# One kernel's setup taken into the ordered lists of its five engine programs

### What is the reference?

```python
# layer 0: stencil, then two quantized linear layers with low-rank terms
du = zX*lap_x + zY*lap_y + zR*y*(1 - y)
def lin(x, W, b, A, B):
    scale = max(abs(W)) / 127
    Wq = clip(round(W/scale), -128, 127) * scale      # w + stop_gradient(wq - w)
    return x @ Wq.T + b + 2.0 * (x @ A.T) @ B.T
x = x + lin(gelu(lin(du, W_fc, ...)), W_proj, ...)
# layer 1: adapter chosen by language, layer norm, then attention + top-2 of 8 experts
h = layernorm(x + relu(x @ W1[lang] + b1[lang]) @ W2[lang] + b2[lang]) * gamma[lang] + beta[lang]
x = x + attention(h, 16 heads) + sum_e combine_e * (h @ W_experts[e] + b_experts[e])
```

### What does the change do?

- The setup's work is cut into units (AM, QZ, AR, TF, BT, LA, WF, HF, LF, LB, WT, HP, LP, HI in five, LR in five, WX in two) that have places of their own in the same lists, so that setup and step 0 are issued in one order.
- SyncE loads the small factors of the first linear layer, then its weight, then x, and only then the second weight.
- Of five elementwise passes over each weight in the quantization three are left: `q - w` and `+ w` are not done.
- Steps 0 to 3 and 12 to 15 get offsets by group of units. All places are new.
- TensorE gets twenty units WU, of four 128 x 128 products each, into a bank from which nobody reads them.
- GpSimd does one more reduction over partitions, of a column of the identity, ahead of the first. Its list for step 0 then reads: AR 0, SU, AR 1, MU, LS.
- SyncE reads back the parts of q and of k as two units, each behind its own writes.

```diff
+    **places("WU", [-33.41, -25.5, 3.22, 7.17, 8.72, 9.04, 10.88, 11.08, 11.15, 11.18, 11.64, 11.89, 12.58, 14.17, 14.33, 14.5, 16.8, 17.01, 27.97, 30.16]),
+    **places("TF", [-100.94, -44.5, -34.35]),
+    **places("LA", [-88.2, -61.01, -50.55, -33.65]),
+    **places("WF", [-51.52, -49.5, -47.62, -27.94]),
+    **places("LB", [-24.5, -24.04, -10.0, -2.19]),
+    **places("WT", [-21.8, -9.13, 0.47, 2.21]),
...
-    **places("HI", [1.45]),
...
+    **places("HI", [-0.71, -0.06, 0.92, 2.1, 2.69]),
...
+    **places("AR", [-2.91, 2.65]),
+    **places("SU", [2.1]),
+    **places("MU", [3.61]),
...
-    **places("RP", [25.82]),
...
+    **places("RP", [26.61, 27.4]),
...
+FIRST_ONLY = ("WU", "TF", "LA", "WF", "LB", "WT", "BT", "RT", "BC", "HF", "HP", "AM", "ZC", "QZ", "LF", "LP", "AR", "HI", "LR", "BX",
+              "WX", "SEL")
...
+SHIFT = {
+    "loads": {0: -3.78, 1: -3.54, 2: -6.8, 3: -0.59, 12: -3.63, 13: -5.43, 14: -4.23, 15: -3.88},
+    "stencil": {0: -0.75, 2: 0.17, 3: -0.31, 12: -0.35, 13: 0.03, 14: -0.04, 15: 0.05},
...
+    "heads": {0: -0.16, 1: 0.76, 2: 0.32, 3: -0.03, 12: 0.41, 13: -0.03, 14: -0.51, 15: -0.28},
...
+    "sums": {0: 1.44, 1: -0.14, 2: -0.26, 3: 0.48, 12: 0.66, 13: -1.45, 14: -0.74, 15: 16.35},
+}
+GROUP_OF = {kind: group for group, kinds in GROUPS.items() for kind in kinds}
+
+
+def place(at, s, u):
+
+    if u[0] in FIRST_ONLY:
+        return at[u]
+    return at[u] + SLOTS * s + SHIFT[GROUP_OF[u[0]]].get(s, 0.0)
+
+
+def order(at):
+
+    work = [(place(at, s, u), s, u) for u in at for s in range(STEPS) if s == 0 or u[0] not in FIRST_ONLY]
+    return [(s, u) for _, s, u in sorted(work)]
...
+            def read_parts(s, i):
                 if s == 0:
 
-                    sp.wait_ge(wex_ready, 2)
-                    sp.wait_ge(rest_split, 3)
+                    sp.wait_ge(wex_ready, 4)
+                    sp.wait_ge(qk_split, 2)
+                    sp.wait_ge(v_split, 1)
+                    sp.wait_ge(bex_split, 1)
                 wait(sp, pe_done["ST"], H * (s - 1))
-                sp.wait_ge(scr_written, 64 * (s + 1))
-                for i, (dst, part) in enumerate(((qs, Q_PART), (ks, K_PART))):
-                    for c, n in enumerate(part):
-                        sp.dma_start(dst[s % 2][16 * c:16 * c + 16, :].rearrange("d (e h) t -> d e (h t)", e=2),
-                                     scr[s % 2, i, n].rearrange("e (d h) t -> d e (h t)", d=HD))\
-                            .then_inc(qk_loaded[s % 2], 16)
+                sp.wait_ge(scr_written[i], 32 * (s + 1))
+                dst, part = ((qs, Q_PART), (ks, K_PART))[i]
+                for c, n in enumerate(part):
+                    sp.dma_start(dst[s % 2][16 * c:16 * c + 16, :].rearrange("d (e h) t -> d e (h t)", e=2),
+                                 scr[s % 2, i, n].rearrange("e (d h) t -> d e (h t)", d=HD))\
+                        .then_inc(qk_loaded[s % 2], 16)
 
             def store(s):
                 sp.wait_ge(att_added, NG * (s + 1))
                 sp.dma_start(out[s].rearrange("(t p) d -> p t d", p=P), acc[:, s % 2]).then_inc(stored[s % 2], 16)
 
+            sp.dma_start(b_fcn[:], a["L0_ffn_B_fc"].rearrange("(p c) r -> p c r", p=P)).then_inc(fc_loaded, 16)
+            sp.dma_start(a_fc[:], a["L0_ffn_A_fc"]).then_inc(fc_loaded, 16)
             sp.dma_start(wfc_n[:], a["L0_ffn_W_fc"].rearrange("(c p) d -> p c d", p=P)).then_inc(w_loaded[0], 16)
-            sp.dma_start(b_fcn[:], a["L0_ffn_B_fc"].rearrange("(c p) r -> p c r", p=P)).then_inc(lora_loaded, 16)
-            sp.dma_start(b_pjn[:], a["L0_ffn_B_proj"].rearrange("(c p) r -> p c r", p=P)).then_inc(lora_loaded, 16)
-            sp.dma_start(wpj_n[:], a["L0_ffn_W_proj"].rearrange("(c p) f -> p c f", p=P)).then_inc(w_loaded[1], 16)
-            sp.dma_start(a_fc[:], a["L0_ffn_A_fc"]).then_inc(lora_loaded, 16)
-            sp.dma_start(a_pj[:], a["L0_ffn_A_proj"]).then_inc(lora_loaded, 16)
-            sp.dma_start(bias_rows[0:8, :], a["L0_ffn_b_fc"].rearrange("(c p) -> c p", p=P)).then_inc(lora_loaded, 16)
-            sp.dma_start(qk_rows[:], a["L1_ffn_b_qkv"][0:2 * D].rearrange("(c p) -> c p", p=P)).then_inc(lora_loaded, 16)
             for i, n in enumerate(("condB_zX", "condB_zY", "condB_zR")):
                 sp.dma_start(z_all[:, i, :], a[n].partition_broadcast(P)).then_inc(z_loaded, 16)
             load_x(0)
+            sp.dma_start(wpj_n[:], a["L0_ffn_W_proj"].rearrange("(c p) f -> p c f", p=P)).then_inc(w_loaded[1], 16)
+            sp.dma_start(b_pjn[:], a["L0_ffn_B_proj"].rearrange("(p c) r -> p c r", p=P)).then_inc(pj_loaded, 16)
+            sp.dma_start(a_pj[:], a["L0_ffn_A_proj"]).then_inc(pj_loaded, 16)
+            sp.dma_start(bias_rows[0:8, :], a["L0_ffn_b_fc"].rearrange("(c p) -> c p", p=P)).then_inc(pj_loaded, 16)
+            sp.dma_start(qk_rows[:], a["L1_ffn_b_qkv"][0:2 * D].rearrange("(c p) -> c p", p=P)).then_inc(pj_loaded, 16)
             for dst, src in ((bpj_bc[:], a["L0_ffn_b_proj"]), (bv_bc[:, 0:D], a["L1_ffn_b_qkv"][2 * D:3 * D]),
                              (bv_bc[:, D:D + E], a["L1_ffn_b_gate"])):
                 sp.dma_start(dst, src.partition_broadcast(P)).then_inc(bias_loaded, 16)
             languages(0)
...
-            for i in range(2):
-                pool.wait_ge(amax_part, i + 1)
-                nc.gpsimd.partition_all_reduce(amax[:, 2 + i:3 + i], amax[:, i:i + 1], P,
-                                               bass.bass_isa.ReduceOp.max).then_inc(amax_all, 1)
-            pool.wait_ge(bias_loaded, 16 * 3)
+
+            nc.gpsimd.partition_all_reduce(amax[:, 4:5], ident[:, 0:1], P, bass.bass_isa.ReduceOp.max)
 
             def unit(s, kind, i):
                 xi = x[:, s % 2, :, 1:D + 1]
-                if kind == "SU":
+                if kind == "AR":
+                    pool.wait_ge(amax_part, i + 1)
+                    nc.gpsimd.partition_all_reduce(amax[:, 2 + i:3 + i], amax[:, i:i + 1], P,
+                                                   bass.bass_isa.ReduceOp.max).then_inc(amax_all, 1)
+                elif kind == "SU":
...
+            def setup(kind, i):
+                if kind == "WU":
+
+
+                    if i == 0:
+                        pe.wait_ge(bias_ready, 1)
+                        pe.wait_ge(bt_ready, 3)
+                    for j in range(4):
+                        mm(banks[4][:, j * P:(j + 1) * P], ident[:], ident[:])
...
+                elif kind == "WF":
+                    half, c = divmod(i, DC)
+                    pe.wait_ge(eff_ready, 1)
+                    for j in range(4):
+                        f = 4 * half + j
+                        ins = mm(o[:, j * P:(j + 1) * P], tq1[:, f * D + c * P:f * D + (c + 1) * P], ident[:], False, j == 3)
+                    ins.then_inc(fc_done, 1)
...
+                if kind in FIRST_ONLY:
+                    return setup(kind, i)
...
+                    if i < DC:
+                        act.wait_ge(qkv_loaded, 32)
+                        nc.scalar.activation(wqk_h[:, i, 0:D].rearrange("p (m d h) -> p m d h", h=8, d=HD),
+                                             by_depth(wqkv_n[:, i, 0:D]), ACT.Copy, scale=0.25)
+                        nc.scalar.activation(wqk_h[:, i, D:2 * D].rearrange("p (m d h) -> p m d h", h=8, d=HD),
+                                             by_depth(wqkv_n[:, i, D:2 * D]), ACT.Copy).then_inc(rest_hi, 1)
+                    elif i == DC:
+                        nc.scalar.activation(wv_h[:, :, 0:D], wqkv_n[:, :, 2 * D:3 * D], ACT.Copy)
+                        nc.scalar.activation(wv_h[:, :, D:D + E], wg_n[:], ACT.Copy).then_inc(rest_hi, 1)
+                    else:
+                        act.wait_ge(wex_loaded[i - 3], 16)
+                        nc.scalar.activation(wex_h[:, i - 3], wex_n[:, i - 3], ACT.Copy).then_inc(rest_hi, 1)
...
-            for i, (w, q) in enumerate(((wfc_n, tq1), (wpj_n, tq2))):
-
-                dve.wait_ge(w_loaded[i], 16)
-                nc.vector.tensor_reduce(amax[:, i:i + 1], w[:].rearrange("p c d -> p (c d)"), AX.X, ALU.max,
...
-                link(nc.vector.tensor_scalar(q[:], wf, amax[:, i:i + 1], MAGIC, ALU.mult, ALU.add))
-                link(nc.vector.tensor_scalar(q[:], q[:], MAGIC, QMIN, ALU.subtract, ALU.max))
-                link(nc.vector.tensor_scalar(q[:], q[:], QMAX, m, ALU.min, ALU.mult))
-                link(nc.vector.tensor_tensor(q[:], q[:], wf, ALU.subtract))
-                nc.vector.tensor_tensor(q[:], q[:], wf, ALU.add).then_inc(eff_ready, 1)
-            dve.wait_ge(consts_made, 1)
...
+                if kind == "AM":
+                    dve.wait_ge(w_loaded[i], 16)
+                    nc.vector.tensor_reduce(amax[:, i:i + 1], (wfc_n, wpj_n)[i][:].rearrange("p c d -> p (c d)"), AX.X, ALU.max,
+                                            apply_absolute_value=True).then_inc(amax_part, 1)
...
+                elif kind == "QZ":
+
+                    dve.wait_ge(amax_all, i + 1)
```

(230 more changed lines are left out.)

292 lines of the change are left out of this document (141 added, 151 removed).

### Where does the old version spend its time?

The page is one execution under the profiler, slowest core; times in us unless marked ns, Lnnn a source line. Parts: engine busy times, 40 slices in busy tenths (PEclk is TensorE's granted clock), DMA queues, the critical chain, the costliest instruction groups (busy, mean ns, idle before and its releaser), DMA issues.

```text
span 789.9 us, 16765 instructions
## 1 busy us (share of the span) xinstructions
PE 742.6 (94%) x5700; PEld 593.6 (75%) x5700; DVE 584.2 (74%) x1562; ACT 474.5 (60%) x901; POOL 377.2 (48%) x431
## 2 busy tenths in 40 slices
PE   4963989999999999999999999999999999999895
PEld 2762969787887878797887878797878878787652
DVE  4865477877878697877777796878778786968672
ACT  1262436575757665675758566666757586666645
POOL 1326736374554546373655546363735555451301
PEclk9876899999999999999999999999999999999999
DMA  6520365427190816436270817355272807142520
GB/s 183 156 60 0 100 82 118 64 81 114 49 145 15 161 24 138 57 99 97 81 115 27 151 20 153 43 125 70 87 109 63 133 22 155 21 102 34 105 30 28
DMA packets 84427, 67.43 MB, mean 85 GB/s; under 512 B 29228, under 2 KB 77672, under 8 KB 84344
## 3 DMA queue, kind: packets, MB, share of 16 engines
q1 hardware_dynamic: 84344, 66.38, 43.7%
HBM read 49.56 MB, written 16.78 MB: 84 GB/s over the span
## 4 chain that ended last, share of the span: by engine, by line
PE 85%; issue 6%; ACT 3%; DVE 2%; DMA 2%; POOL 1%; SPq 1%; POOLq 0%; ACTq 0%; DVEq 0%
PE bank L613 79%; PE bank L715 3%; PE bank L708 2%; DMA ks<-qk_parts 1%; DMA wfc_n<-in_L_ffn_W_fc 1%; SPq L463 1%; ACT pts L912 0%; ACT wex_h L858 0%; PE bank L794 0%; ACT qs L908 0%; DVE wfc_l L985 0%; DVE wpj_l L989 0%; DVE amax L958 0%; ACT act_h L838 0%; ACT gel L846 0%
## 5 line engine op out<-in xcount | busy, mean ns | idle before, releaser
L1019 DVE TENSOR_REDUCE nm<-bank 128x2 f32<-128x512 f32 x256 | 169.7, 684 | 42.6 <-PE bank L613 42.5
L912 ACT ACTIVATE pts<-bank 128x512 f32<-128x512 f32 x256 | 140.4, 595 | 73.6 <-PE bank L613 71.2
L574 POOL TENSOR_TENSOR hid_l<-gel,hid_h 128x512 fp32r<-128x512 f32 x64 | 82.4, 1288 | 63.2 <-DVE hid_h L1068 63.2
L613 PE MATMUL bank<-wex_h,z_h 128*128 128x512 f32 x256 | 107.5, 420 | 0.0
L613 PE MATMUL bank<-wex_h,z_l 128*128 128x512 f32 x256 | 101.4, 396 | 0.0
L613 PE MATMUL bank<-wex_l,z_h 128*128 128x512 f32 x256 | 101.2, 395 | 0.0
L908 ACT ACTIVATE qs<-bank 8x1024 bf16<-8x1024 f32 x64 | 65.1, 1016 | 59.9 <-PE bank L613 59.1
L613 PE MATMUL bank<-ks,qs 96*128 96x256 bf16 x512 | 90.6, 274 | 1.3 <-ACT pts L912 1.1
L613 PE MATMUL bank<-qs,ks 104*128 104x256 bf16 x512 | 86.2, 275 | 2.1 <-ACT qs L908 1.6
L613 PE MATMUL bank<-act_h,wfc_h 128*128 128x256 f32 x256 | 76.2, 298 | 2.2 <-DVE act_l L1042 1.4
L1157 DVE SCALAR_TENSOR_TENSOR acc<-bank,cmb,acc 128x256 f32<-128x256 f32 x128 | 61.2, 478 | 22.8 <-PE bank L613 22.4
(11 more groups left out here) (175 smaller groups left out, 1915.6 us busy)
## 6 DMA issues: line engine op xcount, KB each, us to landing
qk_parts<-qk_parts_sb SPq DMA_DIRECT2D x64, 192.0 KB, 2.3
qs<-qk_parts SPq DMA_DIRECT2D x96, 128.0 KB, 4.4
ks<-qk_parts SPq DMA_DIRECT2D x96, 128.0 KB, 7.4
x<-in_x SPq DMA_DIRECT2D x16, 256.0 KB
wraw<-in_L_cond_W SPq DMA_DIRECT2D x64, 64.0 KB, 5.0
out<-acc SPq DMA_DIRECT2D x16, 256.0 KB, 2.6
up<-in_x SPq DMA_DIRECT2D x16, 128.0 KB
dn<-in_x SPq DMA_DIRECT2D x16, 128.0 KB
```

The lines of the kernel that those rows point to most:

```text
L574: nc.gpsimd.tensor_tensor(hid_l[:, f], gel[:, i % 2], hid_h[:, f].bitcast(F32), ALU.subtract)\
L613: return pe.matmul(o, l, r, start=start, stop=stop)
L912: nc.scalar.activation(pts[:, (H * s + i) % PTS].rearrange("p a b -> p (a b)"), banks[BANK[s, ("ST", i)]][:], ACT.Exp).then_inc(pts_ready, 1)
L1019: nc.vector.tensor_reduce(nm[:, g % 2, :, q], banks[BANK[s, ("S", i)]][:].rearrange("p (q k) -> p q k", q=NT), AX.X, ALU.max, negate=True) ...
```

### How fast was the old version?

| | us |
|---|---|
| median of 3 runs (791.53 to 793.4) | 792.93 |
| profiled execution | 791.73 |
| its span | 789.9 |
| TensorE busy | 742.6 (94%) |
| VectorE / ScalarE / GpSimd busy | 584.2 / 474.5 / 377.2 |

### Did it help?

About level: a run takes 0.39% less time than it did.

| | before | changed |
|---|---|---|
| median of 6 runs, us | 792.03 (789.93 to 793.4) | 789.11 (786.69 to 790.09) |
| span of the profiled execution, us | 789.9 | 787.3 |
| TensorE busy, us | 742.6 | 757.0 |
| VectorE / ScalarE / GpSimd busy, us | 584.2 / 474.5 / 377.2 | 578.5 / 475.2 / 372.2 |

The ratio of the times is 0.9961 (95% interval 0.9944 to 0.9978): the changed kernel is 0.4%, some 3 us, faster. TensorE is busier by 14 us because of the unread products: without them it was busy for 737.9 us.

A forecast was written before the change was run, and what follows sets the result against it. TensorE never rests between 120 and 740 us, so only head and tail can win. The terms +2 - 2 - 4 - 3 make 7 us less than 792.93 us: 786 us predicted, between 774 and 796.

The forecast's parts named there:

- The price of GpSimd's order: Front of the kernel, GpSimd: four changes between elementwise work and reduction instead of two; two more cost 8 to 9 us each.
- The first linear layer of step 0 starts 2 us later: Head: about 15 us saved by dropped passes and earlier x, eaten by two more GpSimd changes; net about +2 us.
- ScalarE lets the first Gelu go 2 us earlier: Head, ScalarE: the first Gelu is no longer held behind the 3.52 us copy of the expert weights; -2 us.
- The unread products lift the clock, 4 us: Head, TensorE: WU products fill gaps like one of 4.15 us and lift the clock of 0.68 behind them; -4 us.
- The middle is untouched: Between 120 and 740 us: TensorE never rests and the change takes no work from it, so nothing is won there.
- The tail gives back 3 us: Tail, some 12 us idle: reading q and k apart and the offsets should give back 3 us.

### Why was the prediction right about the direction and too hopeful on the size?

The forecast was 786 us, a gain of 7 us; the time fell from 792.03 to 789.11 us (ratio 0.9961, interval 0.9944 to 0.9978). **The main cause: the change is 7.6 us ahead at step 12 and loses 5 us of that again in the last three steps and the tail, where the forecast had counted on a gain of 3.** Of the 7.6 us, 5.5 are won in the head, by the shorter quantization and the unread products against what the new order of GpSimd costs, and 2.1 in the middle, by the new places. By the traces the lead is 5.5 us at the end of layer 0 of step 3, 7.6 us at that of step 12, 5.0 us when the combine weights of step 15 are done (the weights by which the experts' outputs are added, once in a step) and 2.6 us at the end.

These are single executions. Two with the same order in the head (the changed kernel and the one without the late offsets) differ by 1.8 us at step 3, and five with the same order at the end by 2.5 us from the last combine weights on. The middle agrees within 0.1 us in all six executions with the new places.

- **The price of GpSimd's order: right in the gaps, too large in what they cost.** It was said that the reductions over partitions and the elementwise work, interleaved, pay a gap of 8 to 9 us at four passages instead of two. The gaps are 8.62, 7.17, 8.42 and 7.00 us. With the second reduction moved next to the first, the two in the middle are gone, step 3 comes 3.7 us earlier and the kernel takes 782.38 us. But the first linear layer of step 0 comes only 4.3 us earlier by it (42.34 instead of 46.63 us), not the 16 to 18 us that two gaps were to cost: the second reduction then waits 10.14 us for VectorE instead. The Trainium skill (GPSIMD Engine Reference, Instruction dispatch) says that the first call to a freshly loaded kernel on GpSimd pays a load of about 6 us which no instruction of the profile shows; the gaps here carry no instruction either, and are one to three microseconds longer. That they are such loads is argued from the pattern, not seen.
- **The first linear layer of step 0 starts 2 us later: 1 us, but partly by luck.** It starts at 46.63 us; before, at 45.67. The forecast set about 15 us won by the shorter quantization and the earlier x against 16 to 18 us for the gaps, and both terms were too large. Of the 15 us only 9.2 (four passes of 2.29 us) had a row, and with these passes put back the layer starts 6.8 us later (53.42 us); no run shows the part of x. What the passes are worth to the kernel is shown: with them put back it takes 793.14 us (ratio 1.0031, interval 1.0008 to 1.0054), so without this saving the change would not have been faster than the kernel before.
- **ScalarE lets the first Gelu go 2 us earlier: right.** It runs at 50.38 us instead of 52.48, in front of the copy of the expert weights instead of behind it. Before, ScalarE went from the copy to the Gelu's table without a pause; now it waits 1.67 us for TensorE ahead of that table.
- **The unread products lift the clock, 4 us: right in kind, nearer 2 to 3 us.** The clock between 40 and 80 us went from 0.68 to 0.90; without these products it is 0.71, and the kernel takes 790.90 us. Between 64 and 80 us TensorE is busy for 12.3 us with them at full clock, and for 3.9 us without them at 0.50 to 0.59. Ahead of the first linear layer they earned nothing that the runs show: without them and, in another execution, with them, it started at 48.58 and 48.68 us, both behind setup products at half clock.
- **The middle is untouched: wrong, to the good.** The reasoning was that TensorE never rests there. But a step takes 43.52 us instead of 43.77 (eight steps, between layer 0 of steps 4 and 12). With the old places it takes 43.77 us again. Where TensorE is shown as always busy, another order of the units can still save time; which neighbours save it was not isolated.
- **The tail gives back 3 us: the step that failed.** It was argued from the 12 us of idle time in the last 50 us and from what the offsets of the last steps and the split reading of q and k were to do; no row showed that the idle time would go. The offsets of steps 12 to 15 work against it: between layer 0 of step 12 and the last combine weights the kernel before takes 167.0 us, and the five executions with these offsets take 168.8 to 169.9 (the changed kernel 169.5). With the offsets taken out this stretch takes 165.7 us, and the kernel 786.47 us. The split reading wins nothing by itself: with all units of the steps at their old places, but q and k read back by two units, the stretch takes 167.0 us and a middle step 43.77, as before the change. Which of the offsets does the harm was not isolated.
- **The rest of the tail, 2.4 us, is a slow clock,** which the forecast did not see. Behind three short waits in step 15, 2.15 us idle in all, TensorE was granted 0.50, that is 1.2 GHz, where the kernel before was granted 1.00 behind waits of 0.75 and 1.65 us. The order does not decide it. Four other executions have the same three waits. With the second weight loaded ahead of x, half clock lasts some ten microseconds as in the changed kernel, and both take 48.4 us from the last combine weights to the end. Without the unread products and with the reductions together it lasts 3 to 4 us, and they take 46.3 and 45.9 us. With the two passes put back the clock stays at 1.00, and the stretch takes 46.0 us, as before the change. So the loss goes with a long slow stretch. What decides whether such waits are followed by one stays open, and so does how many of the changed kernel's executions have it, as one was traced.

The sum of the forecast had a right first half: +2, -2 and -4 us for the head make -4, against -5.5 measured at step 3, though two of its terms were off as told above. The second half had -3 for the tail against +4.9 measured, with 2.1 us of unforeseen gain in the middle.

### What carries over to other kernels?

When units of setup are woven into one order, look at GpSimd's list for passages between partition reductions and elementwise work, and put the reductions next to each other: each passage left 7 to 9 us without an instruction here, and one reduction moved past the elementwise work took 6.7 us off the kernel. Cut the trace into stretches by an instruction that comes once a step, before and after: a small difference at the end can be a large win and a large loss. Look at the same stretch in several executions before giving 2 us of it a cause. Idle time at the end of a pipelined kernel is not a gain until a row shows which wait goes away, and an order that is better in the middle can be worse in the last steps.

### What did the runs show of the hardware?

- Behind a partition reduction GpSimd runs a small copy at once (13.12 us, behind a reduction that starts at 12.82), but the next TENSOR_TENSOR only 6.8 to 9.6 us later, in all eight kernels traced. From elementwise work to a reduction the gap is 7.8 to 9.1 us, and once 11.05.
- Unread products in the gaps pay although they add to TensorE's work: 757.0 us busy instead of 737.9, and a kernel that is 2 to 3 us faster than without them.
- The same order with the same three short waits of TensorE (0.74, 0.67 and 0.56 to 0.64 us, one soon behind the other) was followed by half clock for some ten microseconds in two executions, for 3 to 4 us in two, and by full clock in one. The ten microseconds cost 2 to 2.5 us at the end, the 3 to 4 us nothing that can be told.
